# A four-layer sequence stack: another order of TensorE's work in a slot

## The diff under test

TensorE does the gate inputs first, then queries, keys, the two transposes and the output projection, where it did keys, queries, projection, attention transpose, gate inputs, LSTM transpose. The key product now waits for the gate inputs' copy of the same slot. ScalarE copies the gate inputs ahead of the keys and writes the gate bias for the next slot behind the key copy. The low and high parts of the WO and LSTM input weights are made in slot 4; those of WO move from GpSimd to VectorE.

```diff
@@ gpsimd
-            def split_wo(k):
-                pool.wait_ge(wo_hi_done, k + 1)
-                nc.gpsimd.tensor_tensor(wo_by_k(wo_lo)[:, k], stage_o[k], wo_by_k(wo_hi)[:, k].bitcast(f32),
-                                        ALU.subtract).then_inc(wo_lo_done, 1)
...
-                if slot == 4:
-                    for k in range(KT):
-                        split_wo(k)
@@ scalar
-                wait(act, keys_done, min(v + GATE_X - KEYS + 1, T))
+                wait(act, keys_done, min(v + GATE_X - KEYS, T))
                 wait(act, gate_x_kept, v)
                 nc.scalar.activation(ps_k[:], gate_bias[:, v % 2], ACT.Copy).then_inc(gate_x_seeded, 1)
...
-                if slot in (5, 6):
-                    split_wx(slot - 5)
+                if slot == 4:
+                    split_wx(0)
                 if t is not None:
                     lstm_tanh_c(t)
+                v = step_of(slot, GATE_X)
+                if v is not None:
+                    keep_gate_x(v)
                 u = step_of(slot, KEYS)
                 if u is not None:
                     keep_keys(u)
-                v = step_of(slot, GATE_X)
-                if v is not None and u is not None:
+                v = step_of(slot + 1, GATE_X)
+                if v is not None:
                     seed_gate_x(v)
...
-                if v is not None:
-                    keep_gate_x(v)
...
-                v = step_of(slot + 1, GATE_X)
-                if v is not None and step_of(slot + 1, KEYS) is None:
-                    seed_gate_x(v)
...
                 if slot == 4:
+                    split_wx(1)
                     keep_relay_turned()
@@ vector
+                if slot == 4:
+                    for k in range(KT):
+                        split_w(wo_by_k(wo_lo)[:, k], stage_o[k], wo_by_k(wo_hi)[:, k], wo_hi_done, wo_lo_done, k)
+                    for k in range(KT):
+                        split_w(wx_lo[:, k].rearrange("p h g -> p (h g)"), stage_x[:, k],
+                                wx_hi[:, k].rearrange("p h g -> p (h g)"), wx_hi_done, wx_lo_done, k)
...
-                if slot in (5, 6):
-                    k = slot - 5
-                    split_w(wx_lo[:, k].rearrange("p h g -> p (h g)"), stage_x[:, k],
-                            wx_hi[:, k].rearrange("p h g -> p (h g)"), wx_hi_done, wx_lo_done, k)
@@ tensor
-                wait(pe, gate_x_kept, min(u + KEYS - GATE_X, T))
+                wait(pe, gate_x_kept, min(u + KEYS - GATE_X + 1, T))
...
                 turn_rnn(slot)
+                v = step_of(slot, GATE_X)
+                if v is not None:
+                    project_gates(v)
+                    u = step_of(slot, SCORES)
+                    if u is not None:
+                        project_queries(u)
                 u = step_of(slot, KEYS)
                 if u is not None:
                     project_keys(u)
                 u = step_of(slot, SCORES)
-                if u is not None:
+                if u is not None and v is None:
                     project_queries(u)
...
+                u = step_of(slot, TURN)
+                if u is not None:
+                    turn_att(u)
+                if t is not None:
+                    turn_lstm(t)
                 c, h = divmod(slot - OUT, CHUNK)
                 if 0 <= c < CHUNKS and h < 2:
                     project_out(c, h)
-                u = step_of(slot, TURN)
-                if u is not None:
-                    turn_att(u)
-                v = step_of(slot, GATE_X)
-                if v is not None:
-                    project_gates(v)
-                if t is not None:
-                    turn_lstm(t)
                 if slot + 1 < SLOTS:
                     rnn_inputs(slot + 1)
```

## The program it belongs to

```python
x = x + rnn0(x, cond)        # h = tanh(h @ Wh + x_t @ Wx + b), h0 = cond
x = x + attention(x, cond)   # 16 heads of 64; each step sees a relay (cond) and the steps t-1, t, t+1
x = x + lstm(x, cond)        # a = x_t @ Wx + h @ Wh + b; i, f, o, g; c = f*c + i*g; h = o*tanh(c)
x = x + rnn3(x, cond)
```

## The kernel as it stood

| what | value |
|---|---|
| median of 3 runs | 753.51 us (753.28 to 753.51) |
| the profiled execution | 752.97 us, span 751.2 us |
| PE busy | 686.5 us (91%) |
| DVE busy | 582.9 us (78%) |
| ACT busy | 445.7 us (59%) |
| POOL busy | 424.1 us (56%) |
| granted TensorE clock, mean | 0.992 |

### One profiled run, no edit

The page is one execution under the profiler, slowest core; times in us unless marked ns, Lnnn a source line. Parts: engine busy times, 40 slices in busy tenths (PEclk is TensorE's granted clock), DMA queues, the critical chain, the costliest instruction groups (busy, mean ns, idle before and its releaser), DMA issues.

```text
span 751.2 us, 12936 instructions
## 1 busy us (share of the span) xinstructions
PE 686.5 (91%) x4217; PEld 465.1 (62%) x4217; DVE 582.9 (78%) x964; ACT 445.7 (59%) x1026; POOL 424.1 (56%) x454
## 2 busy tenths in 40 slices
PE   5866889999999999999999999999999999887885
PEld 2544657676667666676666666676666766564542
DVE  2479988888889797888889797988888897886221
ACT  3543365757666665747666666747666665655563
POOL 1338866656566566655666466665666565666001
PEclk9999999999999999999999999999999999999997
DMA  8832111111111021211111021211111110200000
GB/s 319 277 83 71 28 29 29 29 27 34 41 43 43 21 56 25 56 29 36 36 43 43 22 58 22 57 29 42 36 37 44 28 42 17 57 5 12 15 15 15
DMA packets 22114, 36.62 MB, mean 49 GB/s; under 512 B 3616, under 2 KB 11424, under 8 KB 21408
## 3 DMA queue, kind: packets, MB, share of 16 engines
q1 hardware_dynamic: 22048, 35.80, 17.6%
HBM read 13.76 MB, written 4.19 MB: 24 GB/s over the span
## 4 chain that ended last, share of the span: by engine, by line
PE 68%; ACT 12%; issue 9%; DVE 7%; DMA 2%; POOL 1%; SPq 0%; ACTq 0%; DVEq 0%; POOLq 0%
PE ps_lstm L837 16%; PE ps_k L860 7%; PE ps_k L858 7%; PE ps_k L859 7%; ACT gate_x L442 6%; PE ps_o L858 4%; PE ps_o L860 4%; PE ps_o L859 4%; PE ps_att L900 3%; PE ps_q L858 3%; PE ps_q L859 3%; PE ps_q L860 3%; PE ps_hid L826 3%; ACT h L471 2%; ACT ps_lstm L419 2%
## 5 line engine op out<-in xcount | busy, mean ns | idle before, releaser
L837 PE MATMUL ps_lstm<-lstm_wh,h 128*64 128x512 f32 x512 | 123.9, 605 | 19.9 <-ACT h L471 16.8
L335 POOL TENSOR_TENSOR att<-relay_weight,relay_d 128x512 f32<-128x512 f32 x64 | 68.2, 1065 | 107.6 <-DVE relay_weight L667 99.3
L700 DVE TENSOR_TENSOR weighing<-ps_q,key 128x1536 f32<-128x1536 f32 (+1 forms) x84 | 113.7, 1373 | 13.4 <-DMA key<-key 8.8
L340 POOL TENSOR_TENSOR weighing<-weighing 128x512 f32<-128x512 f32 x64 | 85.9, 1343 | 57.2 <-DVE weighing L679 57.2
L679 DVE TENSOR_TENSOR weighing<-ps_w,key 128x1536 f32<-128x1536 f32 (+1 forms) x84 | 113.4, 1369 | 1.1
L707 DVE TENSOR_REDUCE score<-weighing 128x24 f32<-128x1536 f32 x64 | 112.2, 1753 | 2.2
L442 ACT ACTIVATE gate_x<-ps_k 64x512 f32<-64x512 f32 x128 | 75.8, 592 | 51.1 <-PE ps_k L860 50.3
L498 ACT ACTIVATE att_hi<-ps_att 128x512 fp32r<-128x512 f32 x64 | 38.2, 598 | 101.1 <-PE ps_att L900 101.1
L345 POOL TENSOR_TENSOR att<-weighing 128x512 f32<-128x512 f32 x64 | 82.0, 1282 | 9.2
L342 POOL TENSOR_TENSOR weighing<-weighing,att 128x512 f32<-128x512 f32 x64 | 82.1, 1282 | 0.0
L837 PEld LDWEIGHTS ps_lstm<-lstm_wh,h 128*64 128x64 f32 x512 | 31.2, 136 | 81.8 <-ACT h L471 44.1
(11 more groups left out here) (103 smaller groups left out, 1592.2 us busy)
## 6 DMA issues: line engine op xcount, KB each, us to landing
key<-key SPq DMA_DIRECT2D x128, 128.0 KB, 2.2
out<-X SPq DMA_DIRECT2D x16, 256.0 KB, 2.5
X<-x_in SPq DMA_DIRECT2D x10, 256.0 KB, 3.0
rnn_w<-rnn_in SPq DMA_DIRECT2D x2, 512.0 KB, 3.8
key<-wk_in SPq DMA_DIRECT2D x1, 1024.0 KB, 6.4
weighing<-wq_in SPq DMA_DIRECT2D x1, 1024.0 KB, 8.8
lstm_wh<-wv_in SPq DMA_DIRECT2D x1, 1024.0 KB, 10.9
X<-x_in SPq DMA_DIRECT2D x1, 1024.0 KB, 13.3
```

What stands on the lines that cost most here:

```text
L340: nc.gpsimd.tensor_tensor(mix[:, 0], mix[:, 0], mix[:, 1], ALU.add).then_inc(mix_pair, 1)
L700: last = nc.vector.tensor_tensor(prod[:, j:j + n], ps_q[:].unsqueeze(1).broadcast_to([P, n, HALF]), key[:, h, a:a + n], ALU.mult)
L837: last = nc.tensor.matmul(ps_lstm[half * N:(half + 1) * N], h2[:, k], lstm_wh[:, k, half], start=False, stop=(k == KT - 1), skip_group_che ...
```

## On the chip

Run time went up by 22.5%.

The changed kernel takes 921.75 us (median of 4 runs, 919.84 to 925.13) against 753.39 us before in the same runs: the ratio is 1.2247, 95% interval 1.2206 to 1.2288. The forecast had the direction, but its 853 us and its upper bound of 885 us are too low.

A forecast was written before the change was run, and what follows sets the result against it. A one-slot loop over four engines was taken to bound the kernel: 12.3 to 12.4 us per turn against 10.49, a loss of 52 x 1.9 = about 100 us, giving 853 us, range 815 to 885.

The forecast's parts named there:

- The loop: Over one slot, cell update through late key product to next cell update: 12.3 to 12.4 us, against 10.49 per slot before.
- the slots with the output projection: Slots of about 11.7 us that contain the output projection: shorter than the loop, so they lengthen too.
- the way from the cell update to the key copy: VectorE's cell update to ScalarE's key copy: 1.13 us, gate-input copy 1.19, key product 1.64; together 3.96.
- 1.9 us by 52 slots: Loss over some 52 slots with both keys and LSTM: 1.9 us each, about 100 us.
- key copy to score products: ScalarE's key copy 0.58 us, then the key move by DMA 2.2 us, to VectorE's score products; together 2.78.
- score products to next cell update: On VectorE: 5.76 us, 4.84 in slots without the shift and the x2 split, 5.3 on average.
- hand-offs: Between the loop's parts: some 0.3 us, added to the 12.0 us sum to give 12.3 to 12.4.
- the 16.8 us in which the LSTM step waits for h2: TensorE's largest mid-kernel wait, for ScalarE's h2 copy: mostly removable, but not gained, as TensorE is no longer the limit.
- The rival: The loop has slack, TensorE stays the limit and removed waits give about 733 us; chance of faster 0.06.

## Looking back

### Why the direction was right and the size was not

**The main cause.** The changed order makes the key product third in the slot, and the keys come to VectorE so late that one slot becomes a loop over four engines: cell update on VectorE, tanh and gate-input copy on ScalarE, key product on TensorE, key copy on ScalarE, key move by DMA, score products on VectorE, next cell update. Before, the gate-input copy and the key product were not in it, and TensorE set the pace. The number that shows it: with the two ties from the key copy to VectorE cut (scores from old keys, and the high part of xd, the keys' input, made ahead of the key copy) and everything else of the change left in, the kernel took 767.51 us instead of 921.75. With the gate inputs put back behind queries and keys, it took 749.01 us.

**The loop, forecast right.** The prediction summed one turn of this loop to 12.3 to 12.4 us, against 10.49 us per slot before. In the trace after, the turn whose products run at the full clock and in which VectorE does not add the projected attention to x takes 12.39 us. A neighbouring turn takes 12.65 us, but that agreement is luck: part of it ran at the slow clock (mean 0.61), and its work on VectorE was shorter than forecast. The prediction also said that the slots with the output projection don't escape; they don't.

**The step that failed: the way from the cell update to the key copy, put at one length in all slots and at the full clock.** The prediction multiplied 1.9 us by 52 slots and got 100 us. The mean turn is 13.58 us, and 3.09 x 52 = 161 us. The parts of a turn, by the starts in the trace after:

| part of a turn | forecast, us | four turns in a row, us | mean of 52, us |
|---|---|---|---|
| cell update to key copy | 3.96 | 7.32, 4.28, 5.37, 4.25 | 5.24 |
| key copy to score products | 2.78 | 3.04, 3.35, 3.02, 2.98 | 3.05 |
| score products to next cell update | 5.3 | 4.55, 7.20, 4.26, 5.16 | 5.28 |
| hand-offs, not in the parts above | 0.3 to 0.4 | in the parts | in the parts |

- The clock. In every second slot TensorE waits about 3 us for the x2 split (the high and low parts of the LSTM's input, which the gate product needs), and behind such a wait the granted clock was 0.50 (the 1.2 GHz level) for 5.6 us. Gate, query and key products then took 7.15 us (439.12 to 446.27), where 18 matmuls at starts 0.23 us apart and the last one's 0.40 are about 4.3 us. Over the 26 turns that begin behind such a wait, the way from cell update to key copy is 6.21 us on average; in the other 26 it is 4.27. That is 50 of the 69 us that the forecast missed. With matmuls of zeros in these waits the 26 turns need 4.49 us there, and the kernel took 885.04 us, 37 us less. The Trainium skill, "TensorE: Matmul & The Clock Gate", in Part 1 on the clock gate, says that an idle array falls to half its clock, and puts the start-to-start time of 512 columns at 426.7 ns there; the trace agrees, with 0.43 us between starts.
- The path. In 24 of these 26 turns it is not the gate-input copy that the key product waits for, as forecast. It stands behind the gate and query products in TensorE's order, which ran at the slow clock, and began about 1.1 us after the copy had ended (at 444.41 where the copy ended at 443.29). In the other 26 turns, and with the matmuls of zeros in all 52, it began about 0.15 us after the copy. So the path forecast holds at the full clock.
- The hand-offs. At the full clock cell update to key copy took 0.31 us more than its terms, and key copy to score products 0.27, together 0.58 where 0.3 to 0.4 were put down; that is about 12 us in 52 slots. The last 8 us or so lie outside the 52 turns.
- The attention sum, left out without harm. Once in four slots VectorE also adds the projected attention to x, and the x2 split has to wait for that sum. The forecast from score products to the next cell, a mean of 4.84 and 5.76 us, left this out. In the turn that has it the part took 7.20 us (461.52 to 468.72). But the other three took only 4.55, 4.26 and 5.16, so the mean of 5.28 met the 5.3 by luck.

**The waits said not to be gained.** The prediction said that the 16.8 us in which the LSTM step waits for h2, the transposed hidden state, bring nothing, since TensorE is no longer the limit. Right. But it also said that the change can remove most of this wait, and 12.5 us of it are left.

**The rival.** It said that the removed waits show if the loop has slack, with 733 us; 753.5 less 16.8 would have been 736.7. With the gate inputs put back, the kernel has that slack, and it took 749.01 us; 7.9 us of the wait for h2 were still there.

**Not foreseen: a second tie.** With the score products made from older keys, so that they no longer need this slot's key move, and nothing else changed, the kernel still took 825.44 us, since ScalarE's high part of xd stands behind the key copy, and VectorE's low part, ahead of the score products, waits for it. In that trace xd was ready at 459.13 us and its high part started at 462.66. The Trainium skill, "PSUM — Partial Sum Buffer", under "Engine vs sequencer instructions", calls ScalarE's queue strictly first in, first out; the trace agrees, for the copy of ready data waited 3.5 us behind the key copy. With the high part moved ahead of the key copy and the score products left as they were, the kernel took 922.44 us, no less than without that edit (921.75), because the key move ends later.

**Left open.** The slow turns are 50 us longer in the trace, and the matmuls of zeros won back 37 us. How much of the difference is slow clock that they did not remove, and how much is time that they cost themselves, was not separated by a run.

### What to carry to other kernels

Before an engine's order is changed, follow each operation that becomes later through all the engines, until the chain comes back to the engine where it began; if it does within one slot, its sum is a lower bound on the slot, whatever the engines' busy shares say. Write that sum for each kind of slot, since the slots with extra work on the loop count fully, and ask of each new wait of TensorE what clock the matmuls behind it get: here the way from cell update to key copy grew from 4.27 to 6.21 us. A dependency through an engine's own order closes such a loop as well as a semaphore does, and cutting one of two ties can show little or nothing until the other is cut.

### What was not expected of the hardware

A kernel with 288 more matmuls ran 37 us faster. In the changed kernel, after a wait of 3.18 us, TensorE's granted clock was 0.50 for 5.6 us in the middle of a kernel whose mean is 0.918, and these waits come again in every second slot (28 of them, 77.0 us). With TensorE kept busy there, the mean clock was 0.984.
